# Turning the row maxima of a masked attention kernel: DMA transpose of fp16 columns in place of a TensorE turn

**Profiler page.** How to read it: one execution, slowest core, us unless ns; L and a number is a source line. 1 busy time by engine, 2 the same in 40 slices (tenths; PEclk the granted TensorE clock), 3 DMA queues, 4 the chain that set the end, 5 groups by cost and what they waited for, 6 DMA issues and landing times.

```text
span 1355.5 us, 25133 instructions
## 1 busy us (share of the span) xinstructions
PE 1307.9 (96%) x7534; PEld 578.0 (43%) x7534; DVE 1124.3 (83%) x3029; ACT 1162.7 (86%) x2137; POOL 1138.8 (84%) x785
## 2 busy tenths in 40 slices
PE   6899999999999999999999999999999999999998
PEld 2334444444444444444444434444444444444433
DVE  4877898898898898898988887888887888887766
ACT  3398988888888898888889989999999999999884
POOL 5188799999999999999999998988888988888881
PEclk8799999999999999999999999999999999999999
DMA  5322233423333423334323344233333423333312
GB/s 178 86 62 67 70 85 98 111 77 86 92 84 106 109 56 97 88 95 110 91 73 99 97 116 110 71 92 98 87 98 110 108 69 94 101 85 84 94 49 63
DMA packets 103222, 123.50 MB, mean 91 GB/s; under 512 B 19376, under 2 KB 69552, under 8 KB 103088
## 3 DMA queue, kind: packets, MB, share of 16 engines
q1 hardware_dynamic: 103088, 121.91, 33.3%
HBM read 53.48 MB, written 17.29 MB: 52 GB/s over the span
## 4 chain that ended last, share of the span: by engine, by line
PE 76%; POOL 8%; DVE 6%; ACT 6%; issue 4%; DMA 0%; DVEq 0%; POOLq 0%; ACTq 0%
PE pv L985 16%; PE score_k L959 14%; PE score_q L969 13%; PE work L1020 11%; PE work L1050 6%; PE score_k L958 5%; PE work L998 4%; POOL half_sum L512 3%; PE work L1066 3%; ACT prob L655 3%; DVE unused L717 2%; POOL prob_sum L516 2%; DVE x_res L771 2%; PE work L1005 2%; ACT centred L615 1%
## 5 line engine op out<-in xcount | busy, mean ns | idle before, releaser
L717 DVE CUSTOM_DVE_ANT_0 unused<-score_q,mask_q 128x512 bf16<-128x512 f32 x1024 | 682.9, 685 | 181.5 <-PE score_q L969 178.8
L655 ACT ACTIVATE prob<-score_k 128x512 f32<-128x512 f32 x1024 | 588.4, 590 | 110.8 <-PE score_k L959 107.6
L512 POOL TENSOR_TENSOR half_sum<-prob 128x1024 f32<-128x1024 f32 x247 | 591.5, 2395 | 50.8 <-ACT prob L655 28.4
L959 PE MATMUL score_k<-stack 97*128 97x512 f16 x1024 | 391.8, 383 | 10.4 <-ACT score_k L624 10.2
L516 POOL TENSOR_TENSOR prob_sum<-half_sum 128x512 f32<-128x512 f32 x247 | 330.4, 1338 | 84.8 <-PE work L998 67.6
L969 PE MATMUL score_q<-stack 96*128 96x512 f16 x1024 | 391.9, 383 | 8.1 <-DVE row_max L717 4.8
L624 ACT ACTIVATE score_k<-mask_k 128x512 f32<-128x512 bf16 x598 | 357.1, 601 | 18.0
L985 PE MATMUL pv<-prob,v 128*32 128x512 f32 x2048 | 246.6, 599 | 0.0
L959 PEld LDWEIGHTS score_k<-stack 97*128 97x128 f16 x1024 | 99.8, 97 | 173.9 <-issue 82.8
L958 PE MATMUL score_k<-mask_k,ident_b 128*128 128x512 bf16 x426 | 162.8, 382 | 1.5 <-ACT prob L655 1.3
L969 PEld LDWEIGHTS score_q<-stack 96*128 96x128 f16 x1024 | 100.9, 99 | 128.5 <-DVE row_max L717 41.2
(11 more groups left out here) (120 smaller groups left out, 1470.5 us busy)
## 6 DMA issues: line engine op xcount, KB each, us to landing
stack<-qk_parts SPq DMA_DIRECT2D x384, 128.0 KB, 2.4
x_in<-x SPq DMA_DIRECT2D x32, 512.0 KB, 6.9
x_res<-x SPq DMA_DIRECT2D x32, 512.0 KB, 5.3
recip<-recip_rows SPq DMA_DIRECT2D x62, 256.0 KB
x<-x_res SPq DMA_DIRECT2D x16, 512.0 KB, 3.3
out<-x_res SPq DMA_DIRECT2D x15, 512.0 KB, 3.2
prob<-w_qkv SPq DMA_DIRECT2D x2, 768.0 KB, 7.5
prob<-adj SPq DMA_DIRECT2D x1, 1024.0 KB, 8.2
```

Source lines behind the costliest of these rows:

```text
L512: pool.tensor_tensor(half_sum[:], prob[:, h, 0:2, :], prob[:, h, 2:4, :], ALU.add).then_inc(half_done, 1)
L655: nc.scalar.activation(prob[:, s, q, :], score_k[(4 * s + q) % K_BANKS][:], ACT.Exp, scale=1.0 / (ROOT * S_SCALE)).then_inc(prob_done, 1)
L717: nc.vector.tensor_tensor_reduce(out=unused[:, q % 2, :], in0=score_q[q % 2][:], in1=mask_q[:, q, :], scale=1.0, scalar=-3.0e38, op0=ALU.a ...
L959: nc.tensor.matmul(bank[:], k_stack[t.parity(0)][0:STACK + 1, s, PARTS * q:PARTS * (q + 1)], q_stack[t.parity(0)][0:STACK + 1, s, :], star ...
```

**Old kernel.**

| | before |
|---|---|
| time, median of 3 (lowest to highest) | 1357.95 us (1356.88 to 1360.11) |
| the profiled execution: its time, its span | 1357.38 us, 1355.5 us |
| PE, DVE, ACT, POOL busy | 96%, 83%, 86%, 84% |
| granted TensorE clock, mean | 0.99 |
| negation of a group on DVE (16 x 128, line 726) | 64 times, median 274 ns |
| DMA that places a group, issue to landing | 64 times, 1.7 / 2.3 / 5.1 us (min, median, max) |
| mean busy share of the 16 DMA engines, 600 to 900 us | 0.34 |

**Reference program.**

```python
h = jnp.maximum(_layernorm(x, axis=-1), 0.0)
q, k, v = split_heads(h @ w_qkv)               # layer 1 adds biases
attn = einsum('bhnd,bhmd->bhnm', q, k) * scale
attn = where(adj == 0, -inf, attn)             # layer 1 adds -1e9 where adj is 0
attn = softmax(attn, axis=-1)                  # exp(score - row maximum) / row sum
o = einsum('bhnm,bhmd->bhnd', attn, v)
x = x + o @ w_proj + b_proj                    # layer 0 also adds layernorm(o)*gamma+beta
```

**Modification.** The maxima are negated and scaled on DVE from `row_max` in SBUF into 16 columns of an fp16 tile of 128 x 128 (`neg_cols`, zeroed once), one tile per group. SP turns the whole tile by a DMA transpose into `neg_rows`, and a second DMA places its first 16 rows. The PE turn and its waits are gone; other waits that went through it are re-stated. The negations move to (0, 1) and (4, 1) from (0, 2) and (6, 2).

```diff
-ODD_MAX_AT = (0, 2)
-ODD_NEGATE_AT = (0, 2)
-EVEN_MAX_AT = (6, 2)
-EVEN_NEGATE_AT = (6, 2)
+ODD_NEGATE_AT = (0, 1)
+EVEN_NEGATE_AT = (4, 1)
...
-        neg_max = sb("neg_max", [4 * TILES, PARTS], F16)
+        neg_cols = [sb(f"neg_cols{g}", [PARTS, PARTS], F16) for g in range(2)]
+        neg_rows = [sb(f"neg_rows{g}", [PARTS, PARTS], F16) for g in range(2)]
...
+            def turn_max(t, d, g):
+
+                need(sp, neg_max_done[g], t.count(1, d, 1))
+                need(sp, max_placed[g], t.count(16, d))
+                sp.dma_start_transpose(neg_rows[g][:, :].unsqueeze(1), neg_cols[g][:, :]).then_inc(max_turned[g], 16)
+
             def place_max(t, d, g):
 
+                need(sp, max_turned[g], t.count(16, d + 1))
                 dst = q_stack[t.parity(d)][STACK:STACK + 1, 4 * g:4 * g + 4, :]
                 sp.dma_start(dst.rearrange("o h (t n) -> o (h t) n", n=PARTS),
-                             neg_max[:, :]).then_inc(max_placed[g], 16)
+                             neg_rows[g][0:4 * TILES, :]).then_inc(max_placed[g], 16)
...
                 if t.has(0):
-
-                    need(sp, neg_max_done, t.count(2, 1))
-                    place_max(t, 0, 1)
+                    turn_max(t, 0, 1)
                 if t.has(-1) and t.layer(-1) and t.c <= LAST:
                     load_residual(t, -1)
+                if t.has(0):
+                    place_max(t, 0, 1)
...
                 if t.has(1):
-
-                    need(sp, neg_max_done, t.count(2, 1, 1))
-                    place_max(t, 1, 0)
+                    turn_max(t, 1, 0)
                 if t.has(2):
 
                     need(sp, score_k_ready, t.count(32, 0, 24) if t.has(0) else 0)
                     stack_pair(t, 2, 2)
+                if t.has(1):
+                    place_max(t, 1, 0)
...
             def negate_max(t, d, g):
 
-                need(dve, max_turned, t.count(2, d, g + 1))
-
-                need(dve, max_placed[1 - g], t.count(16, d, 16 * g))
-                nc.vector.tensor_scalar(neg_max[:], work[0][0:4 * TILES, 0:PARTS], -1.0 / S_SCALE, None,
-                                        ALU.mult).then_inc(neg_max_done, 1)
+                need(dve, max_done, t.count(32, d, 16 * (g + 1)))
+                need(dve, max_turned[g], t.count(16, d))
+                nc.vector.tensor_scalar(neg_cols[g][:, 0:4 * TILES], row_max[:, 4 * g:4 * g + 4, :].rearrange("p h t -> p (h t)"),
+                                        -1.0 / S_SCALE, None, ALU.mult).then_inc(neg_max_done[g], 1)
...
-            def turn_max(t, d, g):
-
-                need(pe, max_done, t.count(32, d, 16 * (g + 1)))
-                nc.tensor.matmul(work[0][0:4 * TILES, 0:PARTS],
-                                 row_max[:, 4 * g:4 * g + 4, :].rearrange("p h t -> p (h t)"), ident_f[:],
-                                 start=True, stop=True).then_inc(max_turned, 1)
...
-                        if (s, q) == ODD_MAX_AT and t.has(0):
-
+                        if (s, q) == TURN_AT[1] and t.has(2):
                             if t.has(-2):
                                 need(pe, proj_done, t.count(2, -1))
-                            else:
-                                need(pe, neg_max_done, t.count(2, 0, 1))
-                            turn_max(t, 0, 1)
-                        if (s, q) == TURN_AT[1] and t.has(2):
-                            if t.has(0):
-                                need(pe, neg_max_done, t.count(2, 1))
+                            elif t.has(0):
+                                need(pe, v_done, t.count(2, 1))
...
-                        if (s, q) == EVEN_MAX_AT and t.has(1):
-                            need(pe, v_done, t.count(2, 1, 1))
-                            turn_max(t, 1, 0)
```

More of the change, by code:

```diff
@@ L87 @@
 LAID_BY = ('TSSSTSSSSTSTTSSTTSTSSSTSSTSTTTTT', 'SSSTSSSSSSTTSSTSTSTTSSSTSSTSSSTT', 'SSTTSTTSTTSTTSTTSTTSTTSTTSTTSTTT')
-POOL_CONSTS = 8
+POOL_CONSTS = 10
 BIAS_AT = (1, 0)
@@ L300, in build @@
         score_q_ready, max_done = sem("score_q_ready"), sem("max_done")
-        max_turned, neg_max_done = sem("max_turned"), sem("neg_max_done")
+        max_turned, neg_max_done = [sem(f"max_turned{g}") for g in range(2)], [sem(f"neg_max_done{g}") for g in range(2)]
         v_ready, v_done = sem("v_ready"), sem("v_done")
@@ L482, in _ @@
             pool.memset(pick[:], 0.0).then_inc(zeroed, 1)
+            for g in range(2):
+                pool.memset(neg_cols[g][:], 0.0).then_inc(pool_consts, 1)
             pool.memset(ones_f[:], 1.0).then_inc(pool_consts, 1)
@@ L711, in max_of @@
                 if q == 0 and s % 4 == 0:
-                    need(dve, max_turned, t.count(2, 0, s // 4 + 1))
+                    need(dve, neg_max_done[s // 4], t.count(1, 1))
                 dve.wait_ge(mask_made, 1)
@@ L1167, in step @@
                                 else:
-                                    need(pe, neg_max_done, t.count(2, 1))
+                                    need(pe, proj_done, t.count(2, -1))
                             if n == 2:
@@ L1185, in step @@
                                     need(pe, sums_out, t.count(1, 0))
[L1186 to L1190, removed]
+                            if n == 2 and not t.has(1):
+                                need(pe, proj_done, t.count(2, -1))
                             project_out(t, n)
```

**Forecast.** TensorE was taken to bound the kernel where the change acts, with 76% of the chain; 1358 - 16 = 1342 us, plus a little for memsets and DMA traffic, gave 1343 us, range 1334 to 1355.

**After the run.** About level: a run takes 0.20% more time than it did.

The changed kernel took 1360.3 us (median of 12 runs, 1356.29 to 1362.21) against 1356.1 us of the kernel before on the same chip (12 runs, 1355.09 to 1360.11). The ratio is 1.0020, 95% interval 1.0011 to 1.0029: slower by 0.2%, where 1343 us had been forecast.

What follows compares the result with a forecast made beforehand.

Steps and rivals of the forecast that it cites:

- TensorE bounds the kernel where the change acts.: At the turn of g=1: TensorE carries 76% of the chain of waits; ScalarE had just idled 1.53 us.
- VectorE's negation becomes a 16-column operation in SBUF, surely no dearer.: On VectorE: the negation, median 274 ns out of PSUM, costs no more from SBUF, and its wait on TensorE goes.
- A turn takes 0.33 us of TensorE, and of the 21 us of 64 turns 76% or 16 us reach the end.: On TensorE: two turns removed for each of 32 units; the chain share of their time, 16 us, is saved.
- The transpose may take 9 us unnoticed.: On SP and DMA, g=0: transpose issuable at 662.55, placing needed by 671.7 for a step beginning about 674.
- The way to the other side: Transpose takes 11 us or more, or delays stack DMAs; steps begin 2 us late, about 1406 us; slower overall 0.11.

**Why the prediction was wrong.**

The kernel was forecast at 1343 us and took 1360.3 us, 0.2% more than before. **The main cause: VectorE's new negation, from SBUF to SBUF, waits for GpSimd's running operation, and this lateness undid what TensorE gained.** With another VectorE operation over the same 16 columns, batch-norm statistics, which does not wait, put in its place, the kernel took 1351.0 us (ratio to the kernel before 0.9957 instead of 1.0020): the wait is worth 8.5 us. With the negation moved to ScalarE it took 1350.4 us (0.9953), without leaving anything out.

- *"TensorE bounds the kernel where the change acts."* Right in direction: putting the turns back cost 7.9 us (below). The fall of its busy time by 22 us is no support for the 21 counted, since 111 matmul records besides the turns are missing from that trace.
- *"VectorE's negation becomes a 16-column operation in SBUF, surely no dearer."* This is the step that failed. The operation out of PSUM took 260 to 280 ns each time, GpSimd running or not. The new one takes 167 ns undisturbed, but 762 in the mean and 2295 at worst, and 58 of the 64 ended 28 to 35 ns after the end of the GpSimd operation that was running when they started; the one at 1038.78 us, begun during a GpSimd sum that ended at 1040.44, ended at 1040.47. After it VectorE's next maximum is late, and TensorE's next load of a score by query waits 0.93 us for it, against 0.52 with the statistics. VectorE was busy for 33 us more, and in layer 1 the step stayed at 39.68 us (39.65 before), where it is 39.23 with an operation that does not wait. In layer 0 the waiting negations mostly took 0.3 to 0.7 us and cost next to nothing: the typical step did shrink from 41.23 to 41.03 us, against 41.00 with the statistics. But there too two negations of 1743 and 2295 ns each met a step that was 1 to 2 us longer than with the operation that does not wait (40.45 against 39.19 us, 43.18 against 41.16). The trace of the kernel before already gave a hint in its groups by line: VectorE's 128x512 products of two SBUF operands took 951 to 1614 ns in the mean, the additions of the same size with one operand in PSUM 687 and 689. It is only a hint, since the negation has a single SBUF operand.
- *A turn takes 0.33 us of TensorE, and of the 21 us of 64 turns 76% or 16 us reach the end.* The mechanism was right, the size was off. Putting the turns alone (with the waits that guard what they read and write) back into the kernel with ScalarE's negation took it from 0.9953 to 1.0011 of the kernel before, 7.9 us; by the traces 1282.9 against 1294.4 us from the first exponential to the end, 11.5 us. A share of the chain of waits is no factor for a saving: in layer 1, as soon as TensorE comes 0.43 us earlier, the next score by query waits for the bank that VectorE is still reading, and 0.22 us of that are left.
- *The transpose may take 9 us unnoticed.* Right for the steps, though the next step's first exponential stood at 672.25 and not at 674, which leaves 7 us: without the transpose the steps were as long to 0.04 us (39.64 us in layer 1), and it landed in 2.9 us. What was overlooked is the filling of the pipeline, where the first score matmul waited 3.5 us for the placing. From the first of the last six stack issues to the first exponential it took 6.7 us before and 10.1 after, 3.4 us once per launch: 2.1 because the placing now stands behind three more stack issues, 1.3 for the transpose.
- *The way to the other side* (a slow transpose that makes each step late, 1406 us) did not occur.

The sum by the traces: after the fill 1292.9 and 1293.3 us in two executions of the changed kernel against 1294.4 before, that is -11.5 for the turns and about +10 for the waiting negation; with +3.4 in the fill it is about 2 us slower, against 2.7 measured (0.20% of 1356; 4.2 between the medians). The rest is within the scatter of the start: the first exponential of two executions of the same changed kernel stood at 61.9 and 65.5 us. The kernel before was traced only once.

The wait and the turn also hid each other. Added to the kernel before, the same two negations left the typical step of layer 1 at 39.70 us (39.65 without them), and cost 5.6 us in all, mostly in single longer steps. So in layer 1 each of the two alone holds the step at about 39.7 us, and only both gone gives 39.24. Why they hide each other, most likely because VectorE has idle time beside the turn that the wait fits into, was read from the timeline and not tested.

The Trainium skill states in "SBUF — State Buffer", section "Who interferes with whom", that VectorE and GpSimd share a pair of SBUF ports, that a VectorE `tensor_scalar` can take it when its operands allow a two-port mode, and that the one issued second is blocked until the first has finished. This case's trace agrees: the wait at 1038.78 us ended 0.03 us after GpSimd's sum, and so did those of 57 others. The same section says that an operation with one SBUF input outside the two-port modes does not contend; it does not name batch-norm statistics, but their times over the same columns fit that, 164 to 175 ns in all 64 instances.

**What to carry to other kernels.**

Before moving an operand of VectorE from PSUM to SBUF, look at how the operations that have all operands in SBUF fare in the same profile while GpSimd is busy: if like shapes differ by a factor of two, a short operation can cost as much as a long one, and ScalarE (0.2 us here) is the better place. Not every operation with all operands in SBUF waits (the statistics here did not), so read the spread of the very operation, from minimum to maximum, against what GpSimd is doing. A fall in an engine's busy time is only worth as much as the count of its records: compare that first. A saving on the busiest engine counts only as far as its next wait, so follow the next two or three matmuls to the bank or tile that they need. Steps with slack say nothing of the first step: walk the filling of the pipeline once with the new order of issues.

**What was not expected of the hardware.**

- A `tensor_scalar` over 128x16 from SBUF to SBUF, 167 ns alone, took up to 2295 ns beside GpSimd and ended 28 to 35 ns after GpSimd's running operation in 58 of 64 instances, while batch-norm statistics over the same columns took 164 to 175 ns.
- A DMA transpose of 128x128 fp16 in SBUF occupied SP's issue for 1.19 us and landed in 2.9 us (medians; 2.3 to 7.2), where a stack DMA took about 0.65 us to issue (3.92 us for six).
